# A first attention block fed in parts beside a PE that begins on zeros, and quarter-row scores with folded maps in the small attention layers

## The edit

- Start: PE multiplies zeros 12 times before its first product. Block 1 comes in four parts. Part 0 of block 0 and the columns are issued by ACT. The late transfers (bias rows, masks, context rows, maps), issued together behind block 4 before, are cut up and put behind blocks 5 to 11. The keys of step 1 are made before the scores of step 0, and the order of the splits of the first two blocks is changed.
- L1: keys are written apart 4 times and not 16: scores are matmuls over 32 rows (a quarter), four in turn. Values are padded to 32 columns per pair; the output of tile 1 no longer stands behind the query map.
- L2: the query map is folded into the key side and the output map into the value side, ahead of the layer; the query's bias comes in as a matmul. The maps, and the ACT copies behind them, are gone from the layer.
- L3: keys are written apart 2 times per half and not 8, straight from PSUM; scores are over 32 rows. The value copies move from DVE to ACT, and their bias becomes two matmuls per tile in the output.

```diff
 BLOCKS = MLP1_BLOCK + 2
 RAW, RING = 3, 4
+FIRST = 2
+HIGH_FIRST = (0, 0), (0, 1), (0, 2), (1, 0), (0, 3), (1, 1), (1, 2), (1, 3)
+LOW_FIRST = (0, 0), (0, 1), (0, 2), (1, 1), (1, 2), (1, 3)
+LATE = 5
...
+def fetch_part(core, engine, w, i):
+    own = slice(i * PART, (i + 1) * PART)
+    engine.dma_start(core.raw[w][:, i, :], core.dram["weights"][w, :, own]).then_inc(core.first_in[w][i], 16)
...
     def sync(sp):
 
         sp.dma_start(core.ctx_cols[:], dram["ctx_cols"]).then_inc(core.ctx_in, 16)
-        first_part(sp, 0)
         sp.dma_start(core.x[:], dram["x_rows"]).then_inc(core.x_in, 16)
-        sp.dma_start(core.cols[:], dram["cols"]).then_inc(core.small_in, 16)
         sp.dma_start(core.ident[:], dram["ident"]).then_inc(core.small_in, 16)
-        for i in range(1, PARTS):
-            first_part(sp, i)
-
-    def late_sync(sp):
+        fetch_part(core, sp, 0, 1)
+        fetch_part(core, sp, 0, 2)
+        fetch_part(core, sp, 1, 0)
+        fetch_part(core, sp, 0, 3)
+
...
     def scalar(act):
+        fetch_part(core, act, 0, 0)
+        act.dma_start(core.cols[:], dram["cols"]).then_inc(core.small_in, 16)
...
     def gpsimd(pool):
         invert(core, pool, LN1)
         shift_values(pool, 0)
+        pool.wait_ge(core.h_lo_done, CH * (SPLIT_OF[TURN_LN1] + 1))
         pool.wait_ge(core.w_lo_done, PARTS - 1)
-        split_low_part(core, pool, 0, PARTS - 1)
+        for w, i in ((1, 1), (1, 2), (0, 3), (1, 3)):
+            split_low_part(core, pool, w, i)
         for s in range(ALL_PAIRS):
             if s + 1 < ALL_PAIRS:
                 shift_values(pool, s + 1)
+            if s == 0:
+                continue
...
             if s == 0:
+                pe.wait_ge(zeroed, 1)
+                for i in range(12):
+                    pe.matmul(bank(core, BANK_T)[:, 0:P], weight_t[0][:, 0, 0], weight_t[0][:, 0, 0], start=True, stop=True)
                 keys(pe, 0)
                 pe.wait_ge(core.small_in, 32)
                 turn_norm(core, pe, TURN_LN1)
                 values(pe, 0)
                 queries(pe, 0)
+                keys(pe, 1)
                 scores(pe, 0)
+            elif s == 1:
+                queries(pe, s)
+                values(pe, s)
+                turn_weights(pe, s - 1)
+                scores(pe, s)
+                attend(pe, s - 1)
             elif boundary(s):
                 keys(pe, s)
...
 
         for s in range(ALL_PAIRS):
+            if s == 0:
+                take_keys(dve, 0)
+                split_columns(core, dve, 0)
+                split_low_part(core, dve, 1, 0)
+                take_values(dve, 0)
+                take_keys(dve, 1)
+                continue
...
-    VW = 2 * (HD1 + 1)
+    VW = 32
...
+        third["output_maps_tensor"](pe)
+
+        def scores(a, quarters):
+
+            if a == 0:
                 pe.wait_ge(q_done, 1)
                 pe.wait_ge(v_done, 1)
-            if a == 0:
-                pe.wait_ge(k_done, r + 1)
+                pe.wait_ge(k_done, 1)
             else:
-                pe.wait_ge(masked, u - QUARTERS + 1)
+                pe.wait_ge(masked, quarters[-1] + 1)
             for b in range(HB):
-                last = pe.matmul(bank(core, r)[:, b * TOK:(b + 1) * TOK], q[:, a * HB + b].rearrange("p g q -> p (g q)"),
-                                 keys[:, r, b * NT + a].rearrange("p j k -> p (j k)"), start=True, stop=True)
-            last.then_inc(s_made, 1)
+                for r in quarters:
+                    rows_on = slice(r * ROWS_OF, (r + 1) * ROWS_OF)
+                    made = pe.matmul(bank(core, r)[:, b * TOK:(b + 1) * TOK], q[rows_on, a * HB + b].rearrange("p g q -> p (g q)"),
+                                     keys[rows_on, b * NT + a].rearrange("p j k -> p (j k)"), start=True, stop=True)
+                    if b == HB - 1:
+                        made.then_inc(s_made, 1)
 
         def turn_weights(u):
...
+        third["queried_tensor"](pe)
+        stay_warm(core, pe, 7, 7)
+        third["await_early"](pe)
         turn_weights(0)
...
                 turn_rows(0)
...
                 output(0)
             attend(u)
-        stay_warm(core, pe, 3, 4)
+        stay_warm(core, pe, 5, 4)
         turn_rows(1)
-        stay_warm(core, pe, 3, 8)
-        third["maps_tensor"](pe, 0)
+        third["query_bias"](pe, 0)
+        third["query_bias"](pe, 1)
         output(1)
+        stay_warm(core, pe, 5, 3)
         third["scores_tensor"](pe, 0)
-        stay_warm(core, pe, 3, 10)
+        stay_warm(core, pe, 5, 10)
 
     def by_token(t, a):
...
-    def stand_apart(dve, r):
+    def stand_apart(dve):
 
         dve.wait_ge(k_taken, 1)
         for j in range(4):
-            last = dve.tensor_scalar(keys[:, r, :, j, :], key_columns, col(core, "l1_pick", r * 4 + j), None, ALU.mult)
+            last = dve.tensor_scalar(keys[:, :, j, :], key_columns, col(core, "l1_pick", j), None, ALU.mult)
         last.then_inc(k_done, 1)
...
+        for t in range(NT):
+            last = pe.matmul(bank(core, BANK_L)[:, t * D:(t + 1) * D], maps[:, 2, :], core.ctx_rows[:, t, :], start=True, stop=True)
+        last.then_inc(l_made, 1)
...
+    def output_maps_tensor(pe):
+
+        pe.wait_ge(l_done, 1)
         for t in range(NT):
             for ch in range(CH):
                 at = (t * CH + ch) * P
-                last = pe.matmul(bank(core, BANK_L)[:, at:at + P], core.ctx_rows[:, t, ch * P:(ch + 1) * P], maps[:, 2, :], start=True, stop=True)
-        last.then_inc(l_made, 1)
+                last = pe.matmul(bank(core, BANK_LO)[:, at:at + P], ml_rows[:, t, ch * P:(ch + 1) * P], maps[:, 3, :], start=True, stop=True)
+        last.then_inc(lo_made, 1)
...
+    def queried_tensor(pe):
+
         pe.wait_ge(m_done, 1)
-
-    def maps_tensor(pe, t):
-        pe.wait_ge(x_normed, t + 1)
-        pe.matmul(bank(core, BANKS_N[t])[:, 0:D], maps[:, 0, :], core.rows[:, t, :], start=True, stop=True).then_inc(n_made, 1)
-
-    def scores_tensor(pe, t):
-        pe.wait_ge(n_done, t + 1)
+        for t in range(NT):
+            last = pe.matmul(bank(core, BANK_G)[:, t * D:(t + 1) * D], maps[:, 0, :], mm[:, t, :], start=True, stop=True)
+        last.then_inc(g_made, 1)
+
+    def query_bias(pe, t):
+
         for u in range(t * HB, (t + 1) * HB):
             _, b, half = unit(u)
-            for ch in range(CH):
-                last = pe.matmul(bank(core, u)[:, ch * D:(ch + 1) * D], mn[half, t, ch * P:(ch + 1) * P], mm[half, t, :], start=True, stop=True)
-            last.then_inc(s_made, 1)
+            both = mm[half, t, :].rearrange("p (c n) -> p c n", c=1).to_broadcast([SEQ, CH, D])
+            pe.matmul(bank(core, u).rearrange("p (c n) -> p c n", c=CH), col(core, "l2_b", 0)[half].to_broadcast([SEQ, P]), both, start=True, stop=False)
+
+    def scores_tensor(pe, t):
+        pe.wait_ge(x_normed, t + 1)
+        for ch in range(CH):
+            for u in range(t * HB, (t + 1) * HB):
+                _, b, half = unit(u)
+                last = pe.matmul(bank(core, u)[:, ch * D:(ch + 1) * D], core.rows[half, t, ch * P:(ch + 1) * P], g[half, t, :], start=False, stop=ch == CH - 1)
+                if ch == CH - 1:
+                    last.then_inc(s_made, 1)
 
...
             for ch in range(CH):
-                last = pe.matmul(bank(core, BANK_A)[half, 0:D], ml[:, t, ch, half], turned[u % 2][:, ch, :], start=ch == 0, stop=ch == CH - 1)
-            last.then_inc(mo_made, 1)
-
-        def output(t):
-            pe.wait_ge(mo_done, t + 1)
-            pe.matmul(bank(core, BANKS_OUT[t])[:, 0:D], maps[:, 3, :], attended[:, t, :], start=True, stop=True).then_inc(out_made, 1)
+                last = pe.matmul(bank(core, BANKS_A[t])[half, 0:D], ml[:, t, ch, half], turned[u % 2][:, ch, :], start=ch == 0, stop=ch == CH - 1)
+            last.then_inc(a_made, 1)
         for t in range(NT):
             turn_weights(t * HB)
             turn_weights(t * HB + 1)
             if t == 0:
-                maps_tensor(pe, 1)
+                scores_tensor(pe, 1)
             attend(t * HB)
             attend(t * HB + 1)
             if t == 0:
-                scores_tensor(pe, 1)
-                output(0)
-                last_layer["keys_tensor"](pe, 1)
+                last_layer["keys_tensor"](pe)
+                stay_warm(core, pe, 4, 8)
             else:
                 last_layer["turn_first"](pe)
-                output(1)
-                stay_warm(core, pe, 4, 4)
+                stay_warm(core, pe, 4, 6)
...
+    def take_maps(act):
+
+        act.activation(tried[:], core.minus_half[:], ACT.Exp)
+        act.wait_ge(lo_made, 1)
+        act.activation(ml.rearrange("p t c n -> p (t c n)"), bank(core, BANK_LO), ACT.Copy).then_inc(lo_done, 1)
+        act.wait_ge(g_made, 1)
+        act.activation(g.rearrange("p t n -> p (t n)"), bank(core, BANK_G), ACT.Copy).then_inc(g_done, 1)
...
-        if t + 1 < NT:
-            take_map(act, t + 1)
-        act.wait_ge(mo_made, HB * (t + 1))
```

(133 more changed lines are left out.)

334 lines of the change are left out of this document (188 added, 146 removed).

## The computation

```python
# L0: two cross-attention blocks (16 heads of 128) and an MLP
for i in (1, 2):
    h = layer_norm(x); q = h @ wq + bq; k = ctx @ wk + bk; v = ctx @ wv + bv
    k = concat(k, bias_k); v = concat(v, bias_v)          # one key more: 65
    x = x + softmax(q k^T / sqrt(128)) v @ wo + bo
x = x + gelu(layer_norm(x) @ w_fc1 + b_fc1) @ w_fc2 + b_fc2
# L1: grouped attention, 32 query heads of 8 on 8 key heads, then layer norm
q, k, v = x @ Wq + bq, ctx @ Wk + bk, ctx @ Wv + bv
x = layer_norm(softmax(q k^T / sqrt(8) + mask) v @ Wo + bo + x) * gamma + beta
# L2: channel attention: positions are the "features", 256 channels attend to 256
n = Wn @ inorm(x) + bn; m = Wm @ inorm(ctx) + bm; l = Wl @ ctx + bl   # 64 x 64 maps
x = x + Wo @ (softmax(n^T m) applied to l) + bo
# L3: masked self-attention and cross-attention (16 heads of 16), then an MLP
x = x + attention(layer_norm(x), layer_norm(x)) @ w_ao + b_ao
x = x + attention(layer_norm(x), ctx) @ w_co + b_co
x = x + gelu_tanh(layer_norm(x) @ w1 + b1) @ w2 + b2
```

## Baseline

| What | Before |
|---|---|
| Median of 3 runs | 291.36 us |
| The profiled execution, its own time | 291.04 us |
| Its span on the slowest core (core 4) | 289.2 us, cores 284.2 to 289.2 |
| PE / PEld / DVE / ACT / POOL busy | 88 / 78 / 60 / 53 / 52% |
| Chain that ended last, by engine | PE 60%, DVE 20%, issue 5%, DMA 5%, POOL 4%, ACT 3% |
| Stages on the chain (from its pieces) | first products up to 22 us; L0 attention to 156; MLP to 173.6; L1 to 203; L2 to 222; L3 self to 246, cross to 268; MLP to 287 |

### Profiler output for the unedited kernel

How to read it: one execution, slowest core, us unless ns; L and a number is a source line. 1 busy time by engine, 2 the same in 40 slices (tenths; PEclk the granted TensorE clock), 3 DMA queues, 4 the chain that set the end, 5 groups by cost and what they waited for, 6 DMA issues and landing times.

```text
span 289.2 us, 5599 instructions; the slowest of 8 cores (284.2 to 289.2 us)
## 1 busy us (share of the span) xinstructions
PE 253.3 (88%) x2126; PEld 224.9 (78%) x2126; DVE 173.6 (60%) x411; ACT 152.1 (53%) x340; POOL 150.9 (52%) x146
## 2 busy tenths in 40 slices
PE   0929899999997999999988997899789878989896
PEld 0819899999997889999987985699657537657795
DVE  4632555555455456554456997865756975796642
ACT  3343766666672576666635513553366955337341
POOL 0148888797774677777742861651100325447500
PEclk9986999999999999999999999999999979999999
DMA  6986988775565236534330040000400000400001
GB/s 166 177 251 250 243 291 315 184 181 185 181 182 183 54 131 184 184 145 147 130 130 32 0 147 0 3 0 1 147 0 0 2 0 2 146 0 2 0 2 36
DMA packets 7657, 31.94 MB, mean 110 GB/s; under 512 B 848, under 2 KB 1488, under 8 KB 4688
## 3 DMA queue, kind: packets, MB, share of 16 engines
q1 hardware_dynamic: 7632, 31.60, 36.4%
HBM read 31.33 MB, written 0.26 MB: 109 GB/s over the span
## 4 chain that ended last, share of the span: by engine, by line
PE 60%; DVE 20%; issue 5%; DMA 5%; POOL 4%; ACT 3%; SPq 2%; DVEq 0%; ACTq 0%
PE ps L92 12%; PE ps L94 11%; PE ps L93 11%; PE ps L559 6%; DMA values_raw<-in_value_rows 5%; PE ps L539 3%; DVE score L1616 2%; PE ps L295 2%; POOL w_lo L189 2%; PE ps L993 2%; DVE score L1614 2%; DVE stats L219 2%; DVE narrow_top L1618 1%; DVE hidden_hi L884 1%; PE ps L1013 1%
## 5 line engine op out<-in xcount | busy, mean ns | idle before, releaser
L189 POOL TENSOR_TENSOR w_lo<-raw,w_hi 128x512 fp32r<-128x512 f32 x77 | 98.9, 1300 | 28.4 <-ACT w_hi L183 25.0
L183 ACT ACTIVATE w_hi<-raw 128x512 fp32r<-128x512 f32 x80 | 47.2, 627 | 12.4 <-DMA raw<-in_weights 12.0
L92 PE MATMUL ps<-h_hi,w_hi 128*128 128x256 f32 x96 | 27.6, 288 | 0.9 <-DVE h_lo L347 0.7
L92 PE MATMUL ps<-ctx_hi,w_hi 128*128 128x256 f32 x64 | 19.6, 307 | 9.9 <-DVE w_lo L189 7.1
L247 POOL TENSOR_TENSOR rstd<-spread,minus_half 128x1 f32<-128x1 f32 x14 | 8.3, 591 | 38.0 <-DVE spread L227 38.0
L295 PE MATMUL ps<-ident 128*128 128x128 f32 x206 | 28.0, 282 | 0.0
L295 PEld LDWEIGHTS ps<-ident 128*128 128x128 f32 x206 | 25.4, 194 | 2.8 <-issue 2.5
L94 PE MATMUL ps<-h_hi,w_lo 128*128 128x256 f32 x96 | 27.1, 282 | 0.0
L93 PE MATMUL ps<-h_lo,w_hi 128*128 128x256 f32 x96 | 27.0, 282 | 0.0
L758 DVE SCALAR_TENSOR_TENSOR c_lo<-ps,cols,c_hi 128x256 fp32r<-128x256 f32 x32 | 14.0, 479 | 19.5 <-ACT c_hi L664 19.5
L753 DVE TENSOR_TENSOR v<-ps,value_shift 128x512 f32<-128x512 f32 x16 | 11.0, 690 | 24.1 <-PE ps L94 22.6
(11 more groups left out here) (168 smaller groups left out, 696.3 us busy)
## 6 DMA issues: line engine op xcount, KB each, us to landing
raw<-in_weights SPq DMA_DIRECT2D x22, 1024.0 KB, 6.3
values_raw<-in_value_rows SPq DMA_DIRECT2D x16, 256.0 KB, 8.0
row<-in_row SPq DMA_DIRECT2D x1, 1440.0 KB, 12.8
raw<-in_weights SPq DMA_DIRECT2D x4, 256.0 KB, 5.3
ctx_cols<-in_ctx_cols SPq DMA_DIRECT2D x1, 256.0 KB, 3.3
x<-in_x_rows SPq DMA_DIRECT2D x1, 256.0 KB, 5.1
ctx_rows<-in_ctx_rows SPq DMA_DIRECT2D x1, 256.0 KB, 8.6
masks<-in_masks SPq DMA_DIRECT2D x1, 256.0 KB, 13.0
```

What stands on the lines that cost most here:

```text
L92: pe.matmul(out, sh, mh, start=start, stop=False)
L183: act.activation(core.w[w % RING][0][:, i, :], core.raw[w % RAW][:, i, :], ACT.Copy).then_inc(core.w_hi_done, 1)
L189: engine.tensor_tensor(lo[:, i, :], core.raw[w % RAW][:, i, :], hi[:, i, :].bitcast(F32), ALU.subtract).then_inc(core.w_lo_done, 1)
```

## Forecast, written ahead of the run

It took block 1's supply to bound the start, PE the rest of L0, and chains of waiting engines L1 to L3. Terms: 6 + 4 + 5.5 + 1 - 1.5 = 15 us less, making 276 us, between 269 and 284.

## Measured

The changed kernel takes 282.45 us (median of 4 runs, 282.26 to 282.66) against 291.29 us before. That is 8.8 us less, where 15 us less were forecast. The span of the profiled execution falls by 8.6 us, from 289.2 us to 280.6 us.

The account below looks back on a forecast made before the run.

Parts of the forecast that it names:

- DVE as its next limit: L3 self part: DVE, which masks and reduces each unit, becomes the limit; no size of its own.
- 5.5 us for L3: L3: second and first tiles' key copies shrink to a quarter and value copies go to ACT; 5.5 us gained.
- the value copies, counted with 2.3 us: L3: 16 value copies, 4.6 us of DVE, go to ACT, which has slack; half stood ahead of the cross scores.
- The term for the added work: Cost of value copies on ACT, more and smaller score matmuls, and bias matmuls: 1.5 us against the gains.
- The term for the start: Start: early step 1 keys and block 1 in parts give 6 us, kept whole because PE then stays the limit.
- both the gap and the half clock: Start: PE's idle gap gives back about 4 us, its half clock from 22 us on gives 2 us.
- The term for L2: L2: output path loses ACT copy and matmul pair, query side likewise; L1 tile 1 output skips query map; 4 us.
- The term for L1: L1: 12 of 16 key copies go, few on the chain, and quarter scores may overlap; 1 us gained.
- The rival that I named: Start gives nothing; emptier PE in L1 to L3 falls to half clock, costing net 10 us: 293 us; no separate chance.

## Review

### Why the prediction was right in its direction and too large in its gain

The prediction said 276 us, between 269 and 284; measured are 282.45 us against 291.29 us. The path of the gain was named rightly in L3's self part, down to DVE as its next limit. Two terms were far too large (start and L2), one gain hardly came (the value copies), one cost was too small (the bias matmuls), and L1 gave more than was taken. Below, the lead at a place is how much earlier the chain that ended last (the last instruction followed back to what released it) reaches it than in the kernel before.

**The main cause of the gain is that the key copies in front of L3's self scores became few.** From the first masked scores to the last top (the last maximum over scores) this part took 13.3 us before and takes 9.0 us now: 4.3 of the 8.6 us by which the span fell. Eight copies of the second tile had stood on the chain for 2.47 us, and behind them the wide score matmuls of that tile; now there are two copies, of 0.64 us, and DVE, which masks and reduces, is the chain throughout.

Of the 4.3 us, some 1.3 us are half clock. In the kernel before PE stood still for 2.0 us behind the eight copies, and the granted clock fell: it is 0.83 in the window from 230 to 240 us on all eight cores, and 1.00 there in the changed kernel. With both attention parts of L3 put back, two cores kept the full clock, and this part took 12.0 us there and 13.1 to 13.3 us on the other six. The prediction did not have this term. Its 5.5 us for L3 came nearly whole, 4.3 us here, 0.8 us before the first masked scores and 0.45 us in the cross part, but in part by luck: the clock gave 1.3 us that nobody had counted, and the value copies, counted with 2.3 us, gave 0.45 us.

With six copies more per tile and half put in again, written to memory that nothing reads, the kernel took 289.1 us, 3.0 us less than the kernel before. From the end of L0 on its chain was 6.0 us longer than that of the changed kernel: the copies stood on it for 2.10 us twice, and PE behind them ran at half clock, 3.59 us and not 1.80 for 16 products. That is more than the 4.3 us, with the clock down for longer (0.83 in both windows from 220 to 240 us, where only the second had it before), so the test shows that the copies are on the path and does not measure the 4.3 us; what the narrower score matmuls give beside the fewer copies was not tried by itself.

With all of L3 put back the kernel took 284.9 us, 2.5 us more than the changed one: the rest of L3's gain was paid away again, as follows.

**The term for the added work was too small.** I took 1.5 us for value copies, smaller matmuls and bias matmuls together. The bias matmuls alone cost more: without them the kernel took 279.5 us, 2.9 us less, of which 2.3 us lie behind L0 and the rest in a start that happened to be quicker (by the ratios it is 2.3 us too). The chain shows them between the attended rows and the output, 1.06 us and 0.86 us in each of the two attention parts, and the lead falls there from 11.0 to 9.7 us and again from 9.7 to 8.6 us. PE takes these instructions in the order of the program, and the bias stands ahead of the output matmul. It depends on no data of the layer, and yet it was put where everything waits for PE.

**The value copies that left DVE gained about 0.45 us in the cross part, and not 2.3 us.** The rows of the kernel before showed eight of them (half of 4.6 us) right ahead of the cross scores, and I counted them as path. From the end of tile 1's output on PE to the first masked cross scores it took 5.4 us before and takes 4.95 us now. Behind the removed copies lay a second path, almost as long: the context values, the turn of tile 0, its queries, their copies on ACT, the scores. Without the bias matmuls, which hide this gain, the way from the last self top to the first masked cross scores is 12.2 us, against 12.6 us before.

**The term for the start failed by 3.8 us: 6 us were taken, 2.2 us came.** With the start put back alone the kernel took 284.6 us, 2.1 us more (2.7 us by the ratios). The 2.2 us are those of the slowest cores; on the median core L0 ended 1.3 us earlier. The step that failed is that both the gap and the half clock would be taken back, and PE would then be the limit. Three things stood against it:

- The half clock moved and did not go. On the four cores whose first weights land late, the first product is at 8.9 to 10.0 us; PE ends its zeros at 6.0 to 7.0 us, stands still for 2.9 to 3.8 us, and the granted clock is 0.50 to 0.71 in the window from 10 to 14 us (0.50 is 1.2 GHz, the lower of the two levels). Without the 12 matmuls on zeros the granted clock is recorded as 1.00 there, but the first products still begin 0.21 us apart, the pace of the lower level, to 14.1 us on core 6 (to 15.3 us with the zeros). That kernel took 0.4 us more by the ratios and 0.9 us by the medians, so the zeros give about 1 us at most. On the cores whose weights land early they do work: there the first products are 0.12 us apart with them and 0.21 us without.
- What holds PE up most is POOL. It makes the low halves of block 1, 1.3 us each, and these wait for the high halves, which ACT makes behind the queries of step 0. ACT waited 2.85 us for those queries, POOL began at 20.3 us, and from there to 28.1 us it is the chain, with PE idle 2.3 us between 20 and 30 us. With the high halves ahead of the queries on ACT, POOL began at 15.9 us and the kernel took 280.7 us, 1.8 us less (1.0 us by the ratios), and L0 ended 1.8 us earlier. The half clock had little part in that: without the zeros the matmuls had the full pace from 14.3 us on, on the slowest core, and POOL still began at 20.0 us.
- The first products do not start sooner. Before, the first product was at 6.8 to 9.2 us over the eight cores; it is at 7.4 to 10.0 us now. The context columns landed 2.7 to 3.3 us after their issue before, over the eight cores, and 4.6 to 7.2 us after it now, with ACT's transfers beside SyncE's; with the old start put back it was 2.6 to 3.3 us again. This agrees with the Trainium skill (DMA: Bandwidth & Descriptors, Issuing engines are not separate DMA queues): transfers that different engines start share the same 16 DMA engines and interleave. That the second issuer is the cause, and not the new order of the transfers, was not tried by itself.

**The term for L2 failed too: 4 us were taken, 1.6 us came** (lead 4.3 us at the last turn of L1, 5.9 us at L3's first products). The ACT copy of 0.48 us and the matmul pair of 0.70 us at the end of each tile are gone, as the prediction said. But the query's bias is a matmul now, and it was put ahead of the output of L1's second tile, on the path. The chain of the changed kernel (start us, us, what):

```profile
196.57 1.92 PE ps L1323 x8
198.49 1.06 PE ps L1103 x4
...
208.10 1.93 PE ps L1494 x8
210.03 1.78 PE ps L326 x16
211.81 0.45 PE ps L1342 x4
```

The query's bias (L1323) takes 1.92 us between the turned rows and the output (L1103). Later the context keys (L1494) and eight warming matmuls (L326) hold PE from 208.10 to 211.81 us, while DVE has the weights of the next unit ready at 210.4 us: the turn (L1342) begins 1.4 us late. What these two places would give if they were moved was not tried.

**The term for L1 was too small: 1 us was taken, 2.2 us came.** The scores over 32 rows overlap. For the first four units 16 of them take 1.15 us; before, the same number took 3.69 us. The Trainium skill (TensorE: Matmul & The Clock Gate, Part 3: Packing small matmuls — row/col tiling) gives 3.07 times for four row tiles with 512 columns. The trace agrees for these units: 0.072 us a matmul against 0.23 us, about three times, with 256 columns. In the later units eight of them take 1.06 us on the chain, 0.13 us each. How much of the 2.2 us this gives, beside the 12 key copies that are gone, was not tried by itself.

Together the stages give 2.2 + 2.2 + 1.6 + 0.8 up to the first self scores, 4.3 in the self part, and -1.3 and -1.1 at the two outputs: 8.7 us, and the span fell by 8.6 us.

The rival that I named, an emptier PE that falls to half clock over some 20 us of the late layers, came out the other way round: from 100 to 275 us the granted clock is 1.00 on all eight cores, and the one stretch of half clock that the late layers had before, at 234 to 238 us, is gone. The danger is real all the same: the copies put in again brought it back.

### What to carry to other kernels

Before a piece of work is counted as gain because it stands on the chain, look for the path right behind it; in the cross part it was almost as long, and 2.3 us of copies gave 0.45 us. Work that depends on no data of the layer, such as a bias matmul or a warming matmul, belongs where its engine waits; put ahead of an output, eight bias matmuls cost 2.3 us here. A wait behind another engine can cost twice, once for itself and once for the clock that falls during it: here 1.3 us of the 4.3 us that L3's self part gained. When a feed is cut into parts, follow each part through all the engines that touch it: here the first of the three parts could be split at about 15 us, as the run with the splits moved showed, and it lay until 19.5 us behind a copy that waited for PE.

### What the runs showed of the hardware

Twelve zero matmuls that end 3 us before the first product do not keep the full clock: on core 6 the granted clock from 10 to 14 us is 0.50 with them. Without them it is recorded as 1.00, and still the first products are 0.21 us apart, as at 0.50, and not 0.12 us. So the granted clock of a window does not tell the pace of PE's first work; the distance of its matmuls does.

PE's stand of 2.0 us in the kernel before, at 232 to 234 us, was followed by a granted clock of 0.50 to 0.70 from 234 to 238 us. It does not always follow: with L3 put back as it was, PE stood still for 2.1 us at the same place, and two of the eight cores of one execution kept the full clock and were 1.1 to 1.3 us quicker in this part.

The eight cores start unlike in one execution. The first product comes at 7.4 to 7.8 us on cores 1, 3, 5 and 7 and at 8.9 to 10.0 us on cores 0, 2, 4 and 6, and only on the late ones does the granted clock fall before 18 us (on core 1 it falls later, to 0.60 and 0.55 in the windows from 24 to 28 us). Before the change the late ones were 0, 2, 5 and 7. A start that is good for one core has to be looked at on all.
